# The residual's x slices are loaded through SyncE's queue instead of GpSimd's

## The diff under test

The load of a tile's x slice is issued from SyncE's queue (hardware descriptors) instead of GpSimd's (software descriptors). Its waits, its semaphore, its buffers and its place in the order of the program are as before; it now stands in program order behind the `wtc` load of the next chunk instead of behind the `woc` load.

```diff
                     xsl_first = (half == 0 and ec == 0 and ti < 2)
-                    xsl_ld = dma("gpsimd", xsp,
+                    xsl_ld = dma("sync", xsp,
                                  (lambda tt=tt, tb=tb, ec=ec: (xsl[tb][:, :],
                                   bass.AP(x_d.tensor, tt * 128 * E + ec * W2, [[E, 128], [1, W2]]),
                                   False)),
```

## The computation

```python
xn = _layernorm(x, axis=-1)                     # x: (8, 2048, 2048) float32
# attention
q = apply_rope((x @ wq).reshape(B, S, H, D)); k = apply_rope((x @ wk).reshape(B, S, H, D))
v = (x @ wv).reshape(B, S, H, D)                # here x is xn
scores = jnp.einsum('bqhd,bkhd->bhqk', q, k) / math.sqrt(D) + causal
out = jnp.einsum('bhqk,bkhd->bqhd', softmax(scores), v).reshape(B, S, E)
attn = out @ wo
# linear layer
scale = jnp.mean(jnp.abs(weight))
w_t = jnp.clip(jnp.round(weight / (scale + EPS)), -1.0, 1.0) * scale
ffn = jnp.einsum('bsi,oi->bso', xn, w_t) + bias
x = x + attn + ffn
```

## Baseline

| what | before |
| --- | --- |
| time, median of 2 runs | 1999.12 us (1988.45 to 2009.79) |
| the profiled execution's own time | 2008.55 us |
| its span (slowest core, core 5) | 2007.0 us |
| spans of all cores | 1933.2 to 2007.0 us |
| PE busy, share of the span | 1556.5 us, 78% |
| DVE busy | 725.1 us, 36% |
| the output stage's first matmul of wtc | 1379.8 us |
| VectorE waiting for xsl from 1400 us on | 193.3 us, 14 times |
| DMA issue to landing, xsl, median | 2.7 us |

### Its profile

The page is one execution under the profiler, slowest core; times in us unless marked ns, Lnnn a source line. Parts: engine busy times, 40 slices in busy tenths (PEclk is TensorE's granted clock), DMA queues, the critical chain, the costliest instruction groups (busy, mean ns, idle before and its releaser), DMA issues. The chain is left out here.

```text
span 2007.0 us, 29654 instructions; the slowest of 8 cores (1933.2 to 2007.0 us)
## 1 busy us (share of the span) xinstructions
PE 1556.5 (78%) x9096; PEld 892.3 (44%) x9096; DVE 725.1 (36%) x1527; ACT 541.0 (27%) x901; POOL 170.2 (8%) x245
## 2 busy tenths in 40 slices
PE   0143558999999899999999999963786887677779
PEld 0011223444444344444444444422675776566658
DVE  0133332543454574565557445420111111111112
ACT  2234237345544414433352442340000000000000
POOL 1100010110101000000000000000111111111111
PEclk9967779999999999999999999986888898788979
DMA  4976551625555735754573450027446445444542
GB/s 118 174 134 91 58 88 74 116 62 111 103 92 111 124 72 86 128 93 94 90 124 72 61 90 11 6 65 187 98 108 122 102 102 125 101 93 100 125 107 69
DMA packets 338103, 194.94 MB, mean 97 GB/s; under 512 B 240163, under 2 KB 322084, under 8 KB 331556
## 3 DMA queue, kind: packets, MB, share of 16 engines
q0 software_dynamic: 145184, 109.07, 31.0%
q1 hardware_dynamic: 172324, 63.52, 16.6%
q10 hardware_dynamic: 20448, 20.46, 3.1%
HBM read 177.28 MB, written 32.51 MB: 105 GB/s over the span
## 5 line engine op out<-in xcount | busy, mean ns | idle before, releaser
L599 ACT ACTIVATE et<-pC,bias 128x512 bf16<-128x512 f32 (+3 forms) x240 | 149.9, 625 | 594.1 <-PE pC L586 593.7
L950 PE MATMUL pA<-woc,oTh 128*128 128x256 bf16 x896 | 131.2, 308 | 180.1 <-DVE osl L980 142.5
L636 PE MATMUL pF<-et,onms 128*128 128x512 bf16 (+3 forms) x640 | 222.4, 349 | 16.5 <-ACT et L599 12.4
L950 PEld LDWEIGHTS pA<-woc,oTh 128*128 128x128 bf16 x896 | 96.6, 109 | 203.9 <-issue 184.1
L496 PE MATMUL pB<-xnT,wslv 128*128 128x512 bf16 x480 | 117.1, 400 | 88.5 <-DVE prawk L511 88.5
L977 DVE TENSOR_TENSOR osl<-pA,xsl 128x256 f32<-128x256 f32 x64 | 27.2, 425 | 416.6 <-PE pA L957 204.7
L496 PE MATMUL pA<-xnT,wslk 128*128 128x512 bf16 x480 | 115.0, 394 | 67.8 <-DMA xnT<-xnn 67.7
L610 DVE TENSOR_TENSOR et<-et,trim 128x128 bf16<-128x128 bf16 x256 | 57.3, 225 | 269.4 <-ACT et L599 265.4
L638 PE MATMUL pG<-et,vh 128*128 128x512 bf16 (+3 forms) x384 | 136.0, 357 | 0.0
L599 ACT ACTIVATE et<-pD,bias 128x512 bf16<-128x512 f32 (+3 forms) x208 | 130.8, 629 | 1.7 <-PE pD L586 1.3
L586 PE MATMUL pC<-qTh,kTh 128*128 128x512 bf16 (+3 forms) x240 | 83.5, 348 | 56.8 <-ACT et L599 56.8
(11 more groups left out here) (98 smaller groups left out, 2034.3 us busy)
## 6 DMA issues: line engine op xcount, KB each, us to landing
xst<-wf POOLq DMA_DIRECT2D x32, 1024.0 KB, 7.2
xst<-x POOLq DMA_DIRECT2D x16, 1024.0 KB, 15.9
woc<-wo POOLq DMA_DIRECT2D x16, 1024.0 KB, 14.0
xsl<-x POOLq DMA_DIRECT2D x128, 128.0 KB, 2.7
wtc<-wtT_scr SPq DMA_DIRECT2D x16, 1024.0 KB, 6.5
y<-osl ACTq DMA_DIRECT2D x128, 128.0 KB, 1.8
wslq<-wq POOLq DMA_DIRECT2D x16, 512.0 KB, 7.8
wslk<-wk POOLq DMA_DIRECT2D x16, 512.0 KB, 9.5
```

The costliest lines, as they stand in the source:

```text
L599: e.activation(out=et[slot][:, col0:CW], in_=pc_[:, col0:CW], func=AF.Exp, scale=INV_SQRT_D, bias=bias3[:, :]).then_inc(sems["ac"], 1)
L636: e.matmul(pF[:, col0:CW], onm[:, :], et[slot][:, col0:CW], start=(kt == 0), stop=(kt == nkt - 1))
L950: e.matmul(pp[:, 0:W2], lh, woc[ecb][:, it * W2:(it + 1) * W2], start=(it == 0), stop=False)
```

## On the chip

The kernel now needs 4.1% less time.

With the x slices on SyncE's queue the kernel is faster: the ratio to the kernel before is 0.959, 95% interval 0.953 to 0.965. On the 2008.16 us median of all its runs before that is 82 us (70 to 95). The plain median of the changed kernel, 1940.72 us over 12 runs, holds executions in which one die ran at a lower clock and some over 1.5% above the fastest, the profiled one (1941.47 us, both dies alike) among them; the ratio leaves all of these out. The forecast of 98 us on 1999 us is a ratio of 0.951.

What follows compares the result with a forecast made beforehand. The prediction took TensorE in the output stage to be held once per chunk behind DMA. Saved waits of 87 us plus 11 us for the clock gave 1999 - 98 = 1901 us, range 1872 to 1942 us.

Steps and rivals of the forecast that it cites:

- The cause: Output stage: DVE's first add of a chunk needs its x slice, queued behind the 1 MB wo load, which takes 14.0 us.
- The wait left at a boundary, 3 us: Chunk boundaries: the slice lands near 6.5 us plus 1.8 us after issue, so TensorE's wait shrinks to about 3 us.
- The wait before, 9.2 us at a boundary: Chunk boundaries: TensorE's wait shrinks from 9.2 us, saving 6.2 us at each of 14 boundaries, 87 us.
- The clock, 11 us counted: Matmuls after each boundary: a shorter gap may keep the clock up, at most 34 us, a third counted, 11 us.
- The start of the stage, counted as nothing: Output stage's start: x slices stand behind outT_scr and two wtc loads, but a store wait hides that; nothing counted.
- wo alone fits into a chunk: GpSimd's queue in the output stage: it keeps wo alone, whose 14 us fit in a chunk's 28 us.
- The way to the other side: Chunk boundaries: x rows land no earlier, later tiles lose a microsecond each boundary; about 2010 us; slower by over 2%: 0.03.

## Review

### Why the prediction was right in direction and a little high in size

**The cause was right.** Before, the load of a chunk's first x slices stood behind the 1 MB load of wo on GpSimd's queue and landed with it, 13.0 us after issue beside wo's 13.9 at one boundary. VectorE could not drain PSUM, and TensorE idled for 95.7 us over 14 chunk boundaries (median of the 8 cores). The change takes the slices out from behind wo: the first one of a chunk lands 8.6 us instead of 12.4 us after the issue of wtc, the ternary-weight load that leaves at the same time (medians over all boundaries), and the idleness is 42.5 us. Further runs make the place behind wo the cause and not the kind of queue. With the wo loads left out and the slices still on GpSimd's queue the kernel took 0.926 (0.913 to 0.940) of the time before, the output stage 461.5 us, and TensorE did not wait; with them left out on SyncE's queue it took 0.938 (0.930 to 0.947) and the stage 487.4 us. The times overlap, the stages do not on any core: without wo the move costs 26 us of the stage. And with the slices on the old queue but two of them ahead of wo the ratio was 0.963 (0.952 to 0.975) and the stage fell by 46 us, of the 75 that the change brings. The trace of the kernel before has a dose with it: where wo landed after 14 us (cores 4 and 5) TensorE waited 129 to 130 us, where it landed after 11.0 to 11.8 us (the six others) 91 to 98 us.

**The wait left at a boundary, 3 us: right.** Measured 42.5 / 14 = 3.0 us on the median core, and a slice that landed 8.1 us after its issue (median over all boundaries) where 8.3 had been reckoned. The prediction took it as wtc's 6.5 us and a small transfer's 1.8 us in a row. That sum came out, but in part by luck, since its reading is too simple: with the slices on ScalarE's queue, no weight load ahead of them, the one issued 1.8 us behind wtc landed 8.9 us behind the wtc issue (median), no earlier than the 8.6 us of the slice that stands behind wtc in its queue. What brought that run to 0.929 is that the chunk's first slice could leave 1.7 us ahead of wtc and land at 1.1 us, instead of behind wtc's own wait for the chunk's last tile.

**The wait before, 9.2 us at a boundary: right for one core, too much for the time.** This is the term that was mis-sized. It was read on core 5, and there the 87 us of saved waits is what happened: 128.7 to 41.8 us, the output stage (from the first to the last matmul with wtc) from 623.0 to 512.2. But wo landed late only on cores 4 and 5 of that execution. The median core had 95.7 / 14 = 6.8 us at a boundary, and saved 53 us in place of 87. The measured 82 us lies nearer the 75 us by which the median core's stage shrank than the 111 us of core 5. Why wo landed later on two cores, and how often that happens in other executions, no run shows.

**The clock, 11 us counted: too little.** The prediction reckoned at most 34 us if every restart ran at full speed, and credited a third of it. On the median core the stage shrank by 75 us, and the waits by 53, so some 22 us came from matmuls. Before, all 112 restarts over the eight cores took 2.96 to 3.15 us for their first 14 matmuls; after, 60 of 116 took 1.69 us, 35 over 2.5 us, and the rest lay between. In the page's two groups of the resuming bank it can be read (before, core 5: 308 ns over 896 and 286 ns over 960), after, core 7:

```profile
L950 PE MATMUL pA<-woc,oTh 128*128 128x256 bf16 x896 | 122.3, 294 | 104.0 <-DVE osl L980 63.4
...
L953 PE MATMUL pA<-wtc,xnT 128*128 128x256 bf16 x960 | 121.4, 281 | 0.0
```

That is 14 ns x 896 and 5 ns x 960, 17 us between these two cores. The granted clock was low behind the idle gaps. Windows of the kernel before, core 5, in a gap, right behind it, and later in the chunk (columns: window, its length, PE, PEld, DVE, ACT and POOL busy, granted clock, DMA share, GB/s):

```profile
1663.00:1669.00 6.00, 0.00 (x0) 0.00 (x0) 0.00 (x0) 0.00 (x0) 0.00 (x0) 0.76 1.13 160
1672.00:1677.00 5.00, 5.00 (x28) 3.55 (x27) 0.35 (x1) 0.00 (x0) 1.07 (x2) 0.56 0.35 110
1680.00:1690.00 10.00, 10.00 (x94) 8.96 (x92) 2.55 (x6) 0.00 (x0) 1.28 (x3) 1.00 0.21 70
```

Behind the gap it is 0.56, nearly all of it at the lower level of 1.2 GHz, and later 1.00, the level of 2.4 GHz. Behind a 3.46 us gap of the changed kernel the 14 matmuls resumed in 1.69 us, behind a 5.55 us gap (at 1459 us) they took 3.03. The two errors partly cancel, which is luck: 87 + 11 = 98 forecast, 53 + 22 = 75 on the median core, 82 (70 to 95) by the ratio.

**The start of the stage, counted as nothing: right.** There VectorE waits for a y store that is issued behind the outT_scr loads on ScalarE's queue, 18.6 us on core 5 before and 18.7 us on core 7 after. That wo alone fits into a chunk was right as well: it took 12.5 us in the median, and a chunk of the changed kernel about 518.3 / 16 = 32 us.

**The way to the other side did not come.** It had the small rows on the hardware queue land no earlier beside wo, and later tiles lose a microsecond a chunk in SyncE's order. The rows landed 5 us sooner after their issue at the boundary shown, 2.5 us in the median (10.6 to 8.1 us), and what TensorE waits for DVE in the stage fell in all, to 42.5 us. On this the Trainium skill has two sentences that pull apart. "DMA: Bandwidth & Descriptors", section Issuing engines are not separate DMA queues, says that issuing from several engines saves only the sequencer's time; by that rule the change would have brought nothing, and this trace disagrees (13.0 to 7.9 us). The same page, section Queues, rings and completion order, says that each DMA engine takes turns between the queues that have work; the trace agrees in so far as a slice outside wo's queue landed 5 us ahead of wo.

### What to carry to other kernels

Ask of a late small load what stands ahead of it in its own queue and what that is waiting for. A small load that something needs soon should go ahead of bulk prefetches or in a queue without any: here the slices on ScalarE's queue, with only the y stores beside them, gave 0.929 (0.921 to 0.936) where behind wtc they gave 0.959 (0.953 to 0.965). The place in the queue counts twice: behind wo the slice landed with wo, and behind wtc it was not even issued until wtc's own wait was over. And size a gain on the median core: a wait read on the slowest core of one execution (9.2 us a boundary) was a third above the median core's (6.8 us).

### What the runs showed of the hardware that was not expected

- How long wtc takes beside wo went with which of the two is issued first. Issued 0.5 us ahead of wo, wtc landed after 6.4 us in the median, about as with the wo loads left out (6.3 us), as if wo took nothing from it, while wo took 12.5 us. Issued 1.4 us behind wo, wtc took 14.0 us and wo 14.1. With wtc 2.3 us ahead of wo, the slices on GpSimd's queue, they took 7.0 and 13.8 us. Why it is so no run shows.
- A 128 KB slice issued 0.5 us behind wtc on SyncE's queue took 8.1 us in the median, and one issued 1.8 us behind it on ScalarE's 7.2 us, both with wo under way. Issued 1.7 us ahead of wtc, on ScalarE's queue or, with wo left out, on GpSimd's, it took 2.8 us.
